# A fused attention block: the hidden rows in six buffers with the residual added in place, and transfers in other steps

## The diff under test

`h` gets six buffers instead of three; `hres`, its copying DMA, its semaphores and the presetting of `h` are taken out; the residual is added into `h` and `h` is stored from there. The buffer of `h` is free again when its store has landed. The hardware loop goes 4 times over six pairs instead of 8 times over three. In the tables, the second product with the values moves from slot 15 to 16, the third part of the query and key projection and its rotation move, the low block's transfer is fed two slots earlier and stands one slot later in SyncE's order for its pair offset, the image load moves from -46 to -41, and the store from 22 to 25.

```diff
+HB = 6
-VALUES_AT = {LAG + 3 + 2 * g: g for g in range(G)}
-M_HIGH_AT, M_LOW_AT, M_ROW_AT, M_SEND_AT = {5: 0}, {5: 0}, {7: 0}, {8: 0}
-O_AT, ... RESIDUAL_AT, SPILL_AT = ... {22: 0}, {22: 0}
-LOAD_AT = {-46: 0}
+VALUES_AT = {13: 0, 16: 1, 17: 2}
+M_HIGH_AT, M_LOW_AT, M_ROW_AT, M_SEND_AT = {5: 0}, {6: 0}, {7: 0}, {8: 0}
+O_AT, ... RESIDUAL_AT, SPILL_AT = ... {22: 0}, {25: 0}
+LOAD_AT = {-41: 0}
-KEEP_AT = {-4: 0}
-QK_AT, ROTATE_AT = {-17: 0, -16: 1, -13: 2}, {-16: 0, -15: 1, -12: 2}
+QK_AT, ROTATE_AT = {-17: 0, -16: 1, -15: 2}, {-16: 0, -15: 1, -12: 2}
-ROPE_SUM_AT, ROPE_HIGH_AT, ROPE_LOW_AT = {-15: 0, -13: 1, -12: 2}, {-15: 0, -12: 1, -10: 2}, {-14: 0, -11: 1, -7: 2}
-BLOCKS_AT = {-10: 0, -9: 1, -7: 2}
+ROPE_SUM_AT, ROPE_HIGH_AT, ROPE_LOW_AT = {-16: 0, -13: 1, -11: 2}, {-16: 0, -11: 1, -10: 2}, {-14: 0, -10: 1, -9: 2}
+BLOCKS_AT = {-10: 0, -9: 1, -6: 2}
...
-    with engine.Fori(0, 8) as g:
-        for r in range(3, 6):
+    with engine.Fori(0, 4) as g:
+        for r in range(3, 3 + HB):
             steps((g, r))
...
-        h = [sb(f"h{c}", [128, 2, 2, D]) for c in range(3)]
-        hres = [sb(f"hres{c}", [128, 2, 2, D]) for c in range(3)]
+        h = [sb(f"h{c}", [128, 2, 2, D]) for c in range(HB)]
...
-            def keep_h(pair):
-                c = buffer_of(pair)
-                after(sp, s_spill[c], uses_before(pair) * 96)
-                sp.wait_ge(s_h0, pair_no(pair) * 4 + 4)
-                sp.dma_start(hres[c][:, :, :, :], h[c][:, :, :, :]).then_inc(s_res[c], 16)
...
-            for c in range(3):
-                pool.memset(h[c][:, :, :, :], 0.0).then_inc(s_preset, 1)
...
                 if a == 0:
-                    after(dve, s_res[buffer_of(pair)], uses_before(pair) * 16)
+                    after(dve, s_spill[h_buffer(pair)], h_uses_before(pair) * 96)
...
-                if a == 0:
-                    dve.wait_ge(s_res[c], (uses_before(pair) + 1) * 16)
                 dve.wait_ge(s_wo, i + 1)
...
-                    dve.tensor_tensor(hres[c][0:n, a, t, :], hres[c][0:n, a, t, :], ps_b[0:n, t * D:(t + 1) * D], ALU.add)\
+                    dve.tensor_tensor(h[c][0:n, a, t, :], h[c][0:n, a, t, :], ps_b[0:n, t * D:(t + 1) * D], ALU.add)\
```

More of the change, by code:

```diff
@@ L50 @@
 SOFTMAX_AT = {LAG + p: p for p in range(PAIRS)}
-VALUES_AT = {LAG + 3 + 2 * g: g for g in range(G)}
-M_HIGH_AT, M_LOW_AT, M_ROW_AT, M_SEND_AT = {5: 0}, {5: 0}, {7: 0}, {8: 0}
-O_AT, O_LATE_AT, ON_AT, WO_AT, RESIDUAL_AT, SPILL_AT = {18: 0}, {19: 0}, {20: 0}, {21: 0}, {22: 0}, {22: 0}
-LOAD_AT = {-46: 0}
+VALUES_AT = {13: 0, 16: 1, 17: 2}
+M_HIGH_AT, M_LOW_AT, M_ROW_AT, M_SEND_AT = {5: 0}, {6: 0}, {7: 0}, {8: 0}
+O_AT, O_LATE_AT, ON_AT, WO_AT, RESIDUAL_AT, SPILL_AT = {18: 0}, {19: 0}, {20: 0}, {21: 0}, {22: 0}, {25: 0}
+LOAD_AT = {-41: 0}
 CONV_AT = {-38: (0, 3), -37: (3, 6), -36: (6, 8), -35: (8, 11), -34: (11, 12)}
 EMBED_AT, MOMENTS_AT, AGGREGATE_AT, RSTD_AT, NORMALISE_AT = {-33: 0}, {-33: 0}, {-32: 0}, {-30: 0}, {-29: 0}
-KEEP_AT = {-4: 0}
 Z_AT, Z_LOW_AT = {-21: 0, -20: 1}, {-21: 0, -19: 1}
-QK_AT, ROTATE_AT = {-17: 0, -16: 1, -13: 2}, {-16: 0, -15: 1, -12: 2}
+QK_AT, ROTATE_AT = {-17: 0, -16: 1, -15: 2}, {-16: 0, -15: 1, -12: 2}
 V_AT = {-11: 0, -10: 1}
-ROPE_SUM_AT, ROPE_HIGH_AT, ROPE_LOW_AT = {-15: 0, -13: 1, -12: 2}, {-15: 0, -12: 1, -10: 2}, {-14: 0, -11: 1, -7: 2}
-BLOCKS_AT = {-10: 0, -9: 1, -7: 2}
+ROPE_SUM_AT, ROPE_HIGH_AT, ROPE_LOW_AT = {-16: 0, -13: 1, -11: 2}, {-16: 0, -11: 1, -10: 2}, {-14: 0, -10: 1, -9: 2}
+BLOCKS_AT = {-10: 0, -9: 1, -6: 2}
 GROUPS = ((0, 3), (0, 4), (1, 3), (1, 4), (2, 3), (2, 4))
@@ L75, in pair_no @@
 def pair_no(pair):
-    return pair[0] * 3 + pair[1]
+    return pair[0] * HB + pair[1]
 def buffer_of(pair):
@@ L85, in uses_before, with h_buffer, h_uses_before @@
 def uses_before(pair):
-    return pair[0] + pair[1] // 3
+    return pair[0] * (HB // 3) + pair[1] // 3
+def h_buffer(pair):
+    return pair[1] % HB
+def h_uses_before(pair):
+    return pair[0] + pair[1] // HB
 def pair_live(pair):
@@ L274, in phase_one @@
         s_wo = sem("s_wo")
-        s_res = [sem(f"s_res{c}") for c in range(3)]
         s_h1 = sem("s_h1")
-        s_spill = [sem(f"s_spill{c}") for c in range(3)]
+        s_spill = [sem(f"s_spill{c}") for c in range(HB)]
         patch, cls = spill
@@ L283, in phase_one @@
                   (bias_v, dram["bias_v"]), (wo[0:HF], dram["wo"][0:HF]), (wo[HF:], dram["wo"][HF:])]
-        PRESETS = 8 + 3 * 4 + 9
+        PRESETS = 5 + 3 * 4 + 9
         block = ctx.enter_context(nc.Block())
@@ L294, in load_x @@
                              .rearrange("p (c t) -> p c t", c=KC)).then_inc(s_x[a], 16)
-            def keep_h(pair):
-                c = buffer_of(pair)
-                after(sp, s_spill[c], uses_before(pair) * 96)
-                sp.wait_ge(s_h0, pair_no(pair) * 4 + 4)
-                sp.dma_start(hres[c][:, :, :, :], h[c][:, :, :, :]).then_inc(s_res[c], 16)
             def spill_h(image):
                 m, (pair, a) = image_no(image), image
-                c = buffer_of(pair)
+                c = h_buffer(pair)
                 sp.wait_ge(s_h1, m * 2 + 2)
-                for to, source in ((patch[bass.ds(m * P, T0 - NCLS), :], hres[c][NCLS:T0, a, 0, :]),
-                                   (patch[bass.ds(m * P + T0 - NCLS, T1), :], hres[c][0:T1, a, 1, :]),
-                                   (cls[bass.ds(m * NCLS, NCLS), :], hres[c][0:NCLS, a, 0, :])):
+                for to, source in ((patch[bass.ds(m * P, T0 - NCLS), :], h[c][NCLS:T0, a, 0, :]),
+                                   (patch[bass.ds(m * P + T0 - NCLS, T1), :], h[c][0:T1, a, 1, :]),
+                                   (cls[bass.ds(m * NCLS, NCLS), :], h[c][0:NCLS, a, 0, :])):
                     sp.dma_start(to, source).then_inc(s_spill[c], 16)
@@ L349, in steps @@
                             load_x(i)
-                    for q, _ in pairs_due(KEEP_AT, pair, s):
-                        keep_h(q)
                     for i, _ in images_due(SPILL_AT, pair, s):
@@ L365, in _ @@
             over_pairs(sp, steps)
-            for c in range(3):
-                sp.wait_ge(s_spill[c], 96 * len(range(c, B // 2, 3)))
+            for c in range(HB):
+                sp.wait_ge(s_spill[c], 96 * len(range(c, B // 2, HB)))
         @block.gpsimd
@@ L657, in normalise @@
                 for t, (at, n) in enumerate(TILES):
-                    act.activation(z[0:n, a, t, :], h[buffer_of(pair)][0:n, a, t, :], ACT.Identity,
+                    act.activation(z[0:n, a, t, :], h[h_buffer(pair)][0:n, a, t, :], ACT.Identity,
                                    bias=shift[0:n, a, t:t + 1], scale=rstd[0:n, a, t:t + 1]).then_inc(s_z, 1)
@@ L766, in embed_add @@
                 if a == 0:
-                    after(dve, s_res[buffer_of(pair)], uses_before(pair) * 16)
+                    after(dve, s_spill[h_buffer(pair)], h_uses_before(pair) * 96)
                 for t, (at, n) in enumerate(TILES):
-                    dve.tensor_tensor(h[buffer_of(pair)][0:n, a, t, :], ps_c[0:n, t * D:(t + 1) * D], embed[0:n, t, :],
+                    dve.tensor_tensor(h[h_buffer(pair)][0:n, a, t, :], ps_c[0:n, t * D:(t + 1) * D], embed[0:n, t, :],
                                       ALU.add).then_inc(s_h0, 1)
@@ L776, in moments @@
                 for t, (at, n) in enumerate(TILES):
-                    dve.bn_stats(stats[0:n, a, t, :], h[buffer_of(pair)][0:n, a, t, :]).then_inc(s_stats, 1)
+                    dve.bn_stats(stats[0:n, a, t, :], h[h_buffer(pair)][0:n, a, t, :]).then_inc(s_stats, 1)
             def aggregate(image):
```

## What the kernel has to compute

```python
h = tok(x, conv_w, conv_b, cls_token, pos_emb)             # 768 -> 192 per patch
h = concatenate([broadcast(cls_tok), h], axis=1)           # [64, 198, 192]
h = h + attn(layernorm(h), Wq, bq, Wk, bk, Wv, bv, Wo, bo) # rope, causal, 12 heads
h = h + ffn(layernorm(h), ...)                             # 192 patch rows, 6 routed rows
```

## Where the time went without the edit

| what | before |
|---|---|
| median of three runs | 1622.44 us |
| the profiled execution, its own time | 1611.13 us |
| its span in the profile | 1609.4 us |
| TensorE matmul busy in the span | 1466.5 us (91%) |
| VectorE / GpSimd / ScalarE busy | 73% / 51% / 41% |
| DMA moved | 153.96 MB, 43.8% of 16 engines in the main queue |
| mean granted TensorE clock | 0.934 of full speed |

### One profiled run, no edit

How to read it: one execution, slowest core, us unless ns; L and a number is a source line. 1 busy time by engine, 2 the same in 40 slices (tenths; PEclk the granted TensorE clock), 3 DMA queues, 4 the chain that set the end, 5 groups by cost and what they waited for, 6 DMA issues and landing times. The chain is left out here.

```text
span 1609.4 us, 44231 instructions
## 1 busy us (share of the span) xinstructions
PE 1466.5 (91%) x12890; PEld 1225.0 (76%) x12890; DVE 1167.3 (73%) x6064; ACT 658.7 (41%) x1465; POOL 828.8 (51%) x1950
## 2 busy tenths in 40 slices
PE   5789998999999999999999999989689999999978
PEld 4667777777777777777777777766479999999967
DVE  3578777877778778777777777775268888888851
ACT  1234454444544445444444444543333333333321
POOL 4345555555555555455544555553255656666530
PEclk9889999999999989999999999975589999999989
DMA  5567455654566545565455665461161112111100
GB/s 182 113 120 135 104 109 116 129 125 97 111 123 138 108 96 116 116 122 126 97 102 108 127 127 110 76 100 28 48 179 49 56 44 59 44 52 50 48 26 8
DMA packets 79138, 153.96 MB, mean 96 GB/s; under 512 B 12850, under 2 KB 53465, under 8 KB 78553
## 3 DMA queue, kind: packets, MB, share of 16 engines
q1 hardware_dynamic: 78906, 151.17, 43.8%
HBM read 59.47 MB, written 19.46 MB: 49 GB/s over the span
## 5 line engine op out<-in xcount | busy, mean ns | idle before, releaser
L643 ACT ACTIVATE probsT<-ps_t 128x536 f32<-128x536 f32 x384 | 235.2, 612 | 387.2 <-PE ps_t L536 387.0
L462 PE MATMUL ps_c<-conv_w,x 128*128 128x192 f32 (+1 forms) x1536 | 331.1, 349 | 20.4 <-POOL v L382 13.4
L758 DVE CUSTOM_DVE_ANT_0 junk<-ps_s,mask 128x128 f32<-128x128 f32 x768 | 218.5, 285 | 148.7 <-issue 146.3
L760 DVE CUSTOM_DVE_ANT_0 junk<-ps_s,mask 70x198 f32<-70x198 f32 x768 | 272.4, 355 | 0.2 <-issue 0.2
L462 PEld LDWEIGHTS ps_c<-conv_w,x 128*128 128x128 f32 (+1 forms) x1536 | 233.1, 174 | 45.5 <-issue 23.6
L1021 POOL TENSOR_TENSOR hidden_lo<-hidden,hidden_hi 128x384 fp32r<-128x384 f32 x192 | 199.3, 1056 | 132.3 <-DVE hidden_hi L1159 132.3
L432 POOL TENSOR_SCALAR_AFFINE_SELECT probsT<-probsT 128x256 f32<-128x256 f32 (+1 forms) x768 | 250.5, 345 | 0.0
L428 POOL TENSOR_TENSOR pool_carrier<-eps 1x1 f32<-1x1 f32 x384 | 70.3, 183 | 338.0 <-ACT probsT L643 337.6
L1107 ACT ACTIVATE hidden<-f_ps,b 128x384 f32<-128x384 f32 x192 | 111.8, 582 | 235.1 <-PE f_ps L1056 207.6
L520 PE MATMUL ps_s<-qk 48*128 48x128 f32 (+1 forms) x1536 | 170.8, 303 | 30.9 <-DVE negmax L760 15.8
L520 PEld LDWEIGHTS ps_s<-qk 48*128 48x128 f32 (+1 forms) x1536 | 101.8, 170 | 127.4 <-issue 87.0
(11 more groups left out here) (152 smaller groups left out, 2906.8 us busy)
## 6 DMA issues: line engine op xcount, KB each, us to landing
x<-in_x SPq DMA_DIRECT2D x64, 594.0 KB, 5.7
qk<-qk_high SPq DMA_DIRECT2D x256, 148.5 KB, 5.6
qk<-qk_low SPq DMA_DIRECT2D x128, 148.5 KB, 7.5
hres<-h SPq DMA_DIRECT2D x32, 384.0 KB, 5.6
f_h<-h_patch SPq DMA_DIRECT2D x32, 288.0 KB, 2.9
out<-result SPq DMA_DIRECT2D x64, 96.0 KB, 1.7
h_patch<-hres SPq DMA_DIRECT2D x64, 91.5 KB
a<-in_a SPq DMA_DIRECT2D x2, 2880.0 KB
```

What stands on the lines that cost most here:

```text
L462: mm = pe.matmul(ps_c[0:rows, t * D:(t + 1) * D], x[:, a, c, at:at + rows], conv_w[:, c, :], start=(c == 0), stop=(c == KC - 1))
L643: act.activation(probsT[:, p_slot(image, p), :, :], ps_t[:, :, 0:T + T1], ACT.Exp, scale=SCALE)\
L758: dve.tensor_tensor_reduce(junk[0:T0, e, 0:T0], ps_s[e][0:T0, 0:T0], mask0[:, :], -1.0, 1e38, ALU.add, ALU.min, negmax[0:T0, a, 0, e, p:p ...
L760: dve.tensor_tensor_reduce(junk[0:T1, e, T0:T0 + T], ps_s[e][0:T1, T0:T0 + T], mask1[:, :], -1.0, 1e38, ALU.add, ALU.min, negmax[0:T1, a, ...
```

## Expected

TensorE was taken to bound phase one's loop, busy 717 of 756 us, so only idle time could be won: 8.4 + 6 = 14 us off 1622.4 gives 1608 us, range 1588 to 1624 us.

## Timing with the edit

Run time went up by 1.4%.

The kernel after takes 1642.75 us in the median of 4 runs (1640.65 to 1648.56), the kernel before beside it 1620.89 us (1617.77 to 1623.94, 4 runs). The ratio is 1.0144, with a 95% interval of 1.0102 to 1.0186: 1.4% slower.

What follows compares the result with a forecast made beforehand.

Steps and rivals of the forecast that it cites:

- The loop's back edges: Phase one's loop: seven TensorE gaps of about 2.1 us ahead of the score products; four go, winning 8.4 us.
- a full queue drains no sooner for that: DMA queue ahead of the rows of maxima: low blocks start two or three microseconds earlier, but the rows gain nothing thereby.
- 6 us off: TensorE's 23.8 us wait for the rows of maxima: a quarter to a third won, mostly from SyncE and the copy's bytes.
- the copy of the hidden rows: SyncE's queue: the copy of h, issued at 621.84 after the rows at 619.21, does not cause their wait.
- The start: Start of the kernel: without the presets of h it may gain a microsecond.
- the 14 us of my sum: Whole kernel: 8.4 us from back edges plus 6 us from the rows' wait, off 1622.4 us.
- The strongest way to end slower: Exponentials wait for the second values product: half of 612 ns open in 64 images costs 20 us; 1634 us; slower chance 0.10.
- the convolution products behind the values cover it: TensorE after the values products: convolution work hides the exponentials' delay, so the possible 20 us loss does not come.

## Looking back

### Why the prediction was wrong

I forecast 1608 us, 0.8% faster; the kernel became 1.4% slower. The main cause is the new order of three transfers in SyncE's queue: the image load, the low blocks and the store. (The blocks are the high and low parts of the rotated queries and keys; behind them SyncE sends the rows of softmax maxima, a small transfer that TensorE's score products wait for once in a pair of images.) With all three put back in their old steps the changed kernel took 1595.18 us against 1611.67 us for the kernel before, a ratio of 0.9868 in place of 1.0144. The image load is about half of it: with the load alone put back from -41 to -46 the changed kernel takes as long as the kernel before (ratio 1.0006, interval 0.9975 to 1.0037), and with the load alone moved to -41 the kernel before becomes 1.7% slower (1645.04 against 1617.43 us).

**The loop's back edges.** I read seven gaps of about 2.1 us of TensorE ahead of the score products as the back edges, and said that four would go, 8.4 us. Right: three gaps are left, and 7.5 instead of 14.7 us.

**The order of the transfers.** The step that failed is "a full queue drains no sooner for that": it was meant to show that a new order of the same transfers changes nothing for the rows of maxima, of whose wait I even took 6 us off. The order did change it, for the worse. With the same blocks, image and store ahead of them, the rows landed (the completion signal that TensorE waits for came) 7.28 us after their issue in the median pair, instead of 5.86, and TensorE's wait for them went from 30.1 to 39.3 us. Putting load, low blocks and store back in their steps brought the landing to 6.45 us and the wait to 14.2 us. (That wait is shorter than before although the rows land later than before, because a part of the projection now stands ahead of the rows; see below.) Of the 1.4 us by which the rows landed later, the load accounts for 0.3 us, low blocks and store for 0.5 us more; 0.6 us stays with all three put back. So the landing alone does not carry the load's whole effect: put back, the load took 15.4 us off the wait, and 0.34 us in each of 24 pairs of the loop would be 8 us. What the rest of it is, the runs do not show. Full DMA engines moved 127 to 132 GB/s while the blocks had their turn and 168 to 241 GB/s with the image among them, so "full" does not say how soon a queue is empty. Why the engines get through the one order sooner than through the other was not measured. My reading that the copy of the hidden rows was not what held the rows of maxima up fits: without it, and with the transfers in their old order, they landed no earlier (6.45 against 5.86 us). The Trainium skill ("DMA: Bandwidth & Descriptors", section "Queues, rings and completion order") says that each DMA engine takes descriptors from its ring in order; the trace agrees as far as it goes: rows with no blocks ahead of them landed 2.65 to 2.66 us after issue in the median, those behind the blocks 5.86 to 7.29 us.

**The start.** I thought that it might gain a microsecond; one wait for GpSimd there fell from 13.4 to 11.4 us. But I did not look at the transfers of the first pairs. There the load's later step leaves one image 5.2 us late for the patch products; with the load moved alone in the kernel before it was 6.6 us, with the load in its old step nothing.

**The clock.** I treated an idle microsecond as costing one microsecond. Here a late transfer can cost twice: TensorE stands, and after the longer waits it works on at 1.2 GHz. With the load moved alone the waits for the rows grew by 8.8 us, but the time at 1.2 GHz between 160 and 1010 us went from 61.4 to 92.2 us and the matmul busy time in the whole span up by 22.3 us. Together with the late image (6.6 us) that is 37.7 us, against 32.8 us between the spans; smaller waits that shrank make up the rest. In the changed kernel itself that share does not show, since the time at 1.2 GHz did not grow (54.6 us); undoing the load then halved it (27.3 us) and took 9.8 us off the busy time, and undoing all three transfers left 6.9 us of it and took off 14.7 us. The Trainium skill ("TensorE: Matmul & The Clock Gate", section "HAM oscillation — how this bites in real kernels") describes a loop in which a wait for a DMA sends the engine back to the low clock in each round; the changed kernel with the projection's third part put back shows it, at 0.50 of the clock behind a wait of 2.36 us.

**The new wait that is not the cause.** The largest new wait in the profile after, TensorE's 29.9 us for the rotation by VectorE, I had not forecast either. The third part of the query and key projection was moved to one slot behind the second, and TensorE comes to it 0.85 us before VectorE is done. Yet it costs nothing: with that part moved alone the kernel before became faster (0.994) with a wait of 32.9 us, because the rows' wait fell from 30.1 to 1.2 us, and with that part put back the changed kernel became slower, 1709.67 us, because the rows' wait rose from 39.3 to 72.3 us and the time at 1.2 GHz to 184.3 us. The wait and the products of the third part fill time in which TensorE would stand still for the rows anyway, and cut one long wait into two short ones.

**What would have been right by luck.** Without the new order of the transfers the change gains 16.5 us (1611.67 to 1595.18), close to the 14 us of my sum. That would have been luck: the back edges gave 6.7 us of it, but the other large part came with the move of the projection's third part (7.3 us when it was made alone in the kernel before), which I had not counted at all.

**The strongest way to end slower.** I named the softmax's exponentials on ScalarE, which wait for the second product with the values. ScalarE did come to wait for it, 251.0 us in 63 cases, but TensorE waited only 1.6 us for the exponentials in all: that is too little to be the loss. I had thought that the convolution products behind the values cover it, and this fits. The same move does take 0.6 us of work from ahead of the rows.

**What stays open.** With both the third part and the three transfers put back, the changed kernel still took 1664.68 us, 1.0323 of the kernel before. Whether that is the moved product with the values, the low part of the maxima, the rotation's new steps or the wait of 12.9 us for ScalarE's attention output in that kernel was not run apart. With the third part in its new place the same rest of the change cost nothing (0.9868 against 0.9943). How the low blocks and the store share their part, 1.0006 to 0.9868 between them, was not run apart either.

### What to carry to other kernels

A wait in a ledger is worth its time only if nothing behind it waits for something that comes at a time of its own: before counting a wait as loss, ask what the engine would meet next if it were gone. Where a small urgent transfer queues behind bulk, the order of the bulk can matter even though its bytes do not change, so time from issue to landing is what to read, not the share of busy engines. And idle time of TensorE in one piece can cost more than the same time in two: one wait of about 2.6 us in a pair was 67 us dearer here than two of 0.85 and about 1.4 us.

### What the runs showed of the hardware

Short and long waits are different things to TensorE's clock: in the changed kernel with the projection's third part put back (waits for the rows of 2.10 to 3.25 us in the loop) the clock was at 1.2 GHz for 184.3 of 850 us, in the one with the three transfers put back (0.29 to 1.00 us) for 6.9 us, with waits for the same transfer. Block transfers between places of the on-chip memory kept all 16 DMA engines at a full share at 127 to 132 GB/s, against 237 and 241 GB/s in stretches in which an image from DRAM had its turn.
